# A graph layer and a two-expert feed-forward on one core: a GpSimd clear, a root and a one-row product moved within the second stage

## The chip, the cores and the metric

One core of a Trainium2 chip. The metric is the time of one execution on the device, in microseconds (us). Engines are named as in the profile: PE is TensorE, DVE is VectorE, ACT is ScalarE, POOL is GpSimd, SP is SyncE.

## What is computed

The kernel computes two layers over 3125 nodes of 256 features with 50000 edges. The stage that the change touches is the feed-forward of layer 0 ("f0"): one routing decision for all nodes, two experts out of eight, and both experts applied to every node.

```python
xf = layernorm(x)                                   # 3125 x 256
logits = mean(xf, axis=0) @ Wr + br                 # 8 numbers
rw = softmax(softmax(logits) * scale(capacity))
top_w, top_i = top_k(rw, 2); top_w = softmax(top_w)
h = gelu(xf @ W1[e] + b1[e])                        # for the two chosen e
out = sum_e top_w[e] * (h @ W2[e] + b2[e])
x = x + layernorm(out + xf) * gamma + beta
# then the graph part of layer 1, which needs
deg = segment_sum(1, dst);  dinv = deg > 0 ? 1/sqrt(deg) : 0
agg = segment_sum(dinv[src] * dinv[dst] * xn[src], dst)
```

## The kernel before

Nodes are on partitions in 25 tiles of 128 (T); a chunk (CH) is 5 tiles, 640 nodes, and there are 5 chunks (NCH, NI). X is the running sum, MB the normalised rows, XNT their transpose, and ACC (part of the buffer `big`) the neighbour sums: two planes of features (KD) and one of degrees. Each engine runs its own list of instructions in order, and semaphores tie the lists; `stage_end` is a barrier of all five. The ends of the three stages are `stage_end(..., 1)` after the layer-0 graph and mixer part, `stage_end(..., 2)` after f0, and then layer 1.

Stage f0, from the first barrier on, engine by engine:

- POOL clears the two feature planes of ACC (L773), for the sums of layer 1. It then waits for `f0_brow` 2 and adds the bias row to MB in five chunks (L778), and then beta to X in five chunks (L783). Both add to the semaphore `x_beta`.
- PE multiplies the mean by the router's weights (L1293), spreads the two routing weights over the partitions (L1296), waits for the experts' weights (`w_f0`) and for `f0_brow` 1, and spreads the weighted bias row over the partitions into bank 2 of PSUM (L1301, the third `route_mm`). Then comes a hardware loop over the chunks: for each expert eight "up" units of four matmuls (L570, in `up_pe`), each of which needs a count of `f0_upfree`, and then five "down" tiles of eight matmuls (L1313), which need `f0_dfree`. The down tiles use banks 0 to 3, so the third of them writes bank 2; the up units use banks 4 to 7.
- DVE works out the routing in a chain of small operations (L1803 to L1823), asks ACT for three exponentials, releases SP through `routed`, and waits for the weights. It makes the weighted bias row (L1828, L1829: `f0_brow` 1), scales the second weights (L1833), waits for the third `route_mm`, copies the bias row out of PSUM (L1837: `f0_brow` 2), and then takes the degrees through a diagonal and a reduction (L1841, L1842), a comparison (L1844) and a maximum (L1845). For the square root it asks ACT; a reciprocal (L1846) and a product (L1847) follow. Only behind that stands `sem_inc(f0_dfree, U)`, without which no down tile starts. Then DVE adds each down tile to MB (L1869) and does the norm of each chunk (L597 to L1859).
- ACT does the three exponentials (L994), the root of the degrees (`root_of`, L374), then `sem_inc(f0_upfree, 4)`, without which no up unit starts, waits for the weights, and evicts the up units through Gelu (L579). From the second chunk on it does the norm's root, the scaled rows and the table rows of the chunk before.
- SP loads the chosen experts' weights after `routed`, and writes the table of layer 1 (L686) as chunks come ready. After the second barrier and the table's landing POOL gathers rows of that table by 392 indirect transfers (L414).

Of the kernel before, what the change touches and what calls it, by code (L numbers as in the profile page):

```python
# [47 lines left out]
D = 256  # L48
KD = D // P
# [4 lines left out]
NI = T // U  # L54
# [61 lines left out]
NCH = NP // CH  # L116
# [63 lines left out]
def bass_gps_kernel(nc, A, out):  # L180

    with ExitStack() as ctx:
        def sb(name, shape, dt=F32):
            return ctx.enter_context(nc.sbuf_tensor(name, shape, dt))
# [3 lines left out]
        def S(name):  # L188

            if name not in semaphores:  # L190
                semaphores[name] = ctx.enter_context(nc.semaphore(name))
            return semaphores[name]
# [6 lines left out]
        ACC = big[:, KD * NP:KD * NP + (KD + 1) * NA].rearrange("p (k n) -> p k n", k=KD + 1)  # L199
# [3 lines left out]
        ones = sb("ones", [P, P])  # L203
# [29 lines left out]
        dinvc = sb("dinvc", [P, T])  # L233
# [3 lines left out]
        PS = ctx.enter_context(nc.psum_tensor("PS", [P, 8, 512], F32))  # L237
# [5 lines left out]
        def areas(*sizes, start=0):  # L243
            at, found = start, []
            for n in sizes:
                found.append(work[:, at:at + n])
                at += n
            assert at <= NWORK, at
            return found

        def v3(ap, b):
# [29 lines left out]
        f0w1_, f0w2_, f0h_, f0b1_, f0row_, gb0_ = areas(  # L281
            TOPK * KD * F0, TOPK * 4 * D, TOPK * 4 * CH, TOPK * 4, 3 * D, 2 * D, start=GATHER)
# [65 lines left out]
        def stage_end(eng, k):  # L348

            eng.drain().then_inc(S("stages"), 1)  # L350
            eng.wait_ge(S("stages"), 5 * k)
# [4 lines left out]
        def tile_of(ap, t):  # L356
            return ap[:, ds(t, 1), :].rearrange("p a b -> p (a b)")
# [14 lines left out]
        def root_of(fn, ap, scale=1.0):  # L372
            fn.take()
            fn.give(nc.scalar.activation(ap, ap, ACT.Sqrt, scale=scale))  # L374
# [143 lines left out]
        def slot(u):  # L518

            return PS[:, u % 4, 0:D]  # L520

        def slot_free(t, u):


            return t + 1 + {0: 4, 4: 1}.get(u, 0)
# [37 lines left out]
        def up_pe(pe, s, c, weights, rhs, at0, units):  # L563

            for m, w in enumerate(weights):
                for h in range(2):
                    n = m * 2 + h
                    pe.wait_ge(S(s + "_upfree"), at0 + n + 1)
                    for k in range(KD):
                        ins = nc.tensor.matmul(PS[:, 4 + n % 4, 0:HALF], w[k], rhs(k, c * CH + h * HALF),  # L570
                                               start=k == 0, stop=k == KD - 1)
                    ins.then_inc(S(s + "_up"), 1)

        def up_act(act, s, c, units, at0, func, bias, into):
            for m in range(units // 2):
                for h in range(2):
                    n = m * 2 + h
                    act.wait_ge(S(s + "_up"), at0 + n + 1)
                    nc.scalar.activation(into(m)[:, h * HALF:(h + 1) * HALF], PS[:, 4 + n % 4, 0:HALF], func,  # L579
                                         bias=bias(m)).then_inc(S(s + "_upfree"), 1)  # L580

        def epilogue_act(act, base, i):

            act.wait_ge(S("ln_var"), base + i + 1)
            nc.scalar.activation(rs5[:, :], rs5[:, :], ACT.Sqrt).then_inc(S("ln_root"), 1)
            act.wait_ge(S("ln_scale"), base + i + 1)
            act.sem_inc(S("seen"), 1)
            for u in range(U):
                ins = nc.scalar.activation(tile_of(MB, i * U + u), tile_of(MB, i * U + u), ACT.Identity,
                                           bias=nm5[:, u:u + 1], scale=rs5[:, u:u + 1])  # L590
            ins.then_inc(S("mbn"), 1)

        def chunk_stats(v, ch, i):

            v.sem_inc(S("seen"), 1)
            for u in range(U):
                ins = nc.vector.bn_stats(st5[:, u, :], tile_of(MB, i * U + u))  # L597
            ch(ins)
            v.sem_inc(S("seen"), 1)
            for u in range(U):  # L600
                ins = nc.vector.bn_aggr(mv5[:, u, :], st5[:, u, :])
            ch(ins)

        def chunk_var(v):

            nc.vector.tensor_scalar(rs5[:, :], mv5[:, :, 1], 1e-5, None, ALU.add).then_inc(S("ln_var"), 1)
# [129 lines left out]
        def _(pool):  # L736
# [33 lines left out]
            read_rows(pool, 0, xn_dram)  # L770
            stage_end(pool, 1)

            nc.gpsimd.memset(ACC[:, 0:KD, :], 0.0)  # L773

            pool.wait_ge(S("f0_brow"), 2)
            with pool.Fori(0, NI) as i:
                mb = MB[:, ds(i * U, U), :]
# [3 lines left out]
            with pool.Fori(0, NI) as i:  # L781
                xx = X[:, ds(i * U, U), :]
                nc.gpsimd.tensor_tensor(xx, xx, gb0[:, 1:2, :].to_broadcast((P, U, D)), ALU.add)\  # L783
                    .then_inc(S("x_beta"), 1)
            stage_end(pool, 2)
            pool.wait_ge(S("l1_table"), 16 * NI)
            before_pool(pool, 1, xs_dram)
# [50 lines left out]
        def _(act):  # L838
            fn = Asked(act, S("asked"), S("answered"))
# [151 lines left out]
            for k in range(TOPK + 1):  # L991
                fn.take()
                n = E0 if k < 2 else 1
                fn.give(nc.scalar.activation(r0[0:1, 2, 0:n], r0[0:1, 1, 0:n], ACT.Exp))  # L994
            root_of(fn, dinvc[:, :])
            nc.scalar.sem_inc(S("f0_upfree"), 4)  # L996
            act.wait_ge(S("w_f0"), 16 * 8)

            def f0_up(c):
                act.wait_ge(S("f0_dn"), c * U + U)  # L1000
                for e in range(TOPK):
                    up_act(act, "f0", c, 8, c * 16 + 8 * e, ACT.Gelu,
                           lambda m: f0b1_[:, 4 * e + m:4 * e + m + 1], lambda m: f0h[:, e, m, :])

            def table_rows(c):
                root_of(fn, rs[:, c * U:(c + 1) * U])
                act.wait_ge(S("norms"), c + 1)
                for t in range(c * U, (c + 1) * U):
                    nc.scalar.activation(MB[:, t, :], X[:, t, :], ACT.Identity, bias=sc[:, 1, t:t + 1],
                                         scale=sc[:, 0, t:t + 1]).then_inc(S("ln_mb_act"), 1)  # L1010

            for c in range(NCH):
                f0_up(c)
                if c > 0:
                    epilogue_act(act, NI + NPART, c - 1)
                    table_rows(c - 1)
# [96 lines left out]
        def _(pe):  # L1113
# [178 lines left out]
            for k in range(KD):  # L1292
# [4 lines left out]
                .then_inc(S("route_mm"), 1)  # L1297
            nc.tensor.sem_inc(S("f0_dn"), U)
            pe.wait_ge(S("w_f0"), 16 * 8)
            pe.wait_ge(S("f0_brow"), 1)  # L1300
            nc.tensor.matmul(PS[:, 2, 0:D], ones[0:1, :], f0row_[0:1, 2 * D:3 * D], start=True, stop=True)\  # L1301
                .then_inc(S("route_mm"), 1)
            with pe.Fori(0, NCH) as c:
                for e in range(TOPK):
                    up_pe(pe, "f0", c, [[f0w1[:, e, k, m * P:(m + 1) * P] for k in range(KD)] for m in range(4)],
                          lambda k, at: XNT[:, k, ds(at, HALF)], c * 16 + 8 * e, 8)
                pe.wait_ge(S("f0_upfree"), c * 16 + 16 + 4)
                pe.wait_ge(S("f0_w2s"), 1)
                for u in range(U):
                    pe.wait_ge(S("f0_dfree"), slot_free(c * U + u, u))  # L1310
                    for e in range(TOPK):
                        for k in range(4):
                            ins = nc.tensor.matmul(slot(u), f0h[:, e, k, u * P:(u + 1) * P], f0w2[:, e, k, :],  # L1313
                                                   start=(e, k) == (0, 0), stop=(e, k) == (TOPK - 1, 3))
                    ins.then_inc(S("f0_dn"), 1)
# [24 lines left out]
            for c in range(-(-T // 4)):  # L1340
                if c >= 2:
# [3 lines left out]
                                 start=True, stop=True).then_inc(S("dinv_mm"), 1)  # L1345
# [88 lines left out]
            for c in range(TOPK * NI):  # L1434
                pe.wait_ge(S("f1_high"), c + 1)
                pe.wait_ge(S("f1_both"), c + 1)
                for u in range(U):
                    ins = nc.tensor.matmul(PS[:, 7, 0:2 * NTILE], lows[:, c % 2, u, :],
                                           both[:, c % 2, u, :, :].rearrange("p a n -> p (a n)"),
                                           start=(c, u) == (0, 0), stop=(c, u) == (TOPK * NI - 1, U - 1))  # L1440
# [51 lines left out]
        def _(v):  # L1492
            ch = Chain(v, S("dve"))
            fn = Asked(v, S("asked"), S("answered"))
# [366 lines left out]

            nc.vector.sem_inc(S("f0_dfree"), U)
            v.wait_ge(S("w_f0n"), 32)
            v.wait_ge(S("x_beta"), NI)
            for c in range(NCH):
                for u in range(U):
                    t = c * U + u
                    v.wait_ge(S("f0_dn"), t + 1 + U)
                    nc.vector.tensor_tensor(tile_of(MB, t), tile_of(MB, t), slot(u), ALU.add)\  # L1869
                        .then_inc(S("f0_dfree"), 1)  # L1870
                v.wait_ge(S("f0_dfree"), c * U + 2 * U)
                v.wait_ge(S("x_beta"), NI + c + 1)
                chunk_stats(v, ch, c)
                chunk_var(v)
                chunk_scale(v, ch, NI + NPART, c)
                v.wait_ge(S("mbn"), c + 1)
                chunk_add(v, ch, c, gb0, False)
                table_norms(c)
# [362 lines left out]
```

## Time and profile before

| | |
|---|---|
| median of 3 runs | 1777.71 us (1771.54 to 1782.69) |
| the profiled execution, its own time | 1775.96 us |
| its span in the trace | 1774.2 us |
| mean granted clock of PE | 0.889 of full speed |
| busy: PE, DVE, ACT, POOL | 1462.5, 984.1, 634.0, 996.4 us |
| stage f0, from barrier to barrier | about 631 to 863 us of the span |

The profile is of one execution. Times inside it count from the start of the span. Busy time is an average over three stages with different limits, so the stretch of f0 has to be read by itself.

### The profile page before, as it was taken

How to read it: one execution, taken by the hardware profiler on the slowest of the kernel's cores; microseconds unless marked ns; L12 is line 12 of the kernel's file. 1: busy time of each engine (PE TensorE's matmuls, PEld its weight loads, DVE VectorE, ACT ScalarE, POOL GpSimd, SP SyncE). 2: the span in 40 equal slices, each digit the busy share in tenths (PEclk: the TensorE clock that was granted, in tenths of full speed). 3: DMA queues.
4: the chain of work that ended last, by engine and by line, in shares of the span. 5: the costliest groups of instructions: out<-in, count | busy, mean ns of one | idle time of the engine just before them, and what ended most of it. 6: DMA issues, size and time to landing. Idle time of an engine off the chain costs nothing.

```text
span 1774.2 us, 28734 instructions
## 1 busy us (share of the span) xinstructions
PE 1462.5 (82%) x9858; PEld 1343.6 (76%) x9858; DVE 984.1 (55%) x2927; ACT 634.0 (36%) x1814; POOL 996.4 (56%) x970
## 2 busy tenths in 40 slices
PE   1999999989898619999589899899888449999950
PEld 1889988988788507777388899889888349999950
DVE  8338778887979751223577763323332473333337
ACT  2445564655564422454422112212111103333322
POOL 3657777767676334000377777777776334555513
PEclk9999999999999759999778779889998669999985
DMA  6323333333232110000333334434343651222243
GB/s 211 110 81 99 99 100 98 103 88 101 79 97 77 48 60 1 15 15 15 121 103 104 104 93 120 120 106 120 105 121 99 235 178 63 73 67 69 70 150 103
DMA packets 87206, 169.33 MB, mean 95 GB/s; under 512 B 20304, under 2 KB 49275, under 8 KB 87070
## 3 DMA queue, kind: packets, MB, share of 16 engines
q0 software_dynamic: 43776, 119.60, 22.8%
q1 hardware_dynamic: 42945, 47.39, 8.1%
q8 instruction: 77, 1.26, 0.3%
q10 hardware_dynamic: 348, 0.60, 0.1%
q14 instruction: 60, 0.48, 0.1%
HBM read 145.82 MB, written 21.70 MB: 94 GB/s over the span
## 4 chain that ended last, share of the span: by engine, by line
PE 63%; DVE 23%; issue 4%; ACT 4%; POOL 1%; DMA 1%; DVEq 1%; SPq 0%; POOLq 0%; ACTq 0%
PE PS L427 16%; PE PS L1458 7%; PE PS L1470 6%; PE PS L1356 5%; PE PS L570 5%; PE PS L1313 5%; PE PS L1374 5%; DVE work L1642 3%; DVE work L1742 2%; PE PS L1189 2%; PE PS L1224 1%; PE PS L1149 1%; DVE big L440 1%; POOL work L414 1%; DVEq L438 1%
## 5 line engine op out<-in xcount | busy, mean ns | idle before, releaser
L414 POOL DMA_INDIRECT work<-xs_table,tables x392 | 383.3, 978 | 300.8 <-issue 298.1
L414 POOL DMA_INDIRECT work<-xn_table,tables x392 | 399.1, 1018 | 182.5 <-issue 136.8
L427 PE MATMUL PS<-work 128*128 128x80 f32 x3136 | 427.5, 296 | 43.4 <-issue 23.1
L427 PEld LDWEIGHTS PS<-work 128*128 128x128 f32 x3136 | 414.5, 212 | 52.6 <-issue 30.0
L440 DVE TENSOR_TENSOR big<-big,PS 128x240 f32 (+1 forms) x196 | 71.0, 362 | 279.1 <-PE PS L427 179.1
L877 ACT ACTIVATE work<-work,tables 128x80 f32<-128x80 bf16 x392 | 109.1, 352 | 137.3 <-DVE work L1742 137.0
L1044 ACT ACTIVATE work<-PS,work 128x128 f32<-128x128 f32 x200 | 56.1, 373 | 225.3 <-PE PS L1356 225.1
L1089 ACT ACTIVATE work<-PS,f0r 128x128 f32<-128x128 f32 x256 | 73.0, 368 | 156.6 <-PE PS L1458 156.6
L1458 PEld LDWEIGHTS PS<-tables,work 128*128 128x128 f32 x1024 | 122.1, 196 | 2.7 <-issue 1.1
L1458 PE MATMUL PS<-tables,work 128*128 128x128 f32 x1024 | 122.4, 279 | 0.7 <-DVE work L2147 0.7
L1470 PE MATMUL PS<-work 128*128 x512 | 119.4, 379 | 0.0
L1356 PE MATMUL PS<-work 128*128 128x128 f32 x800 | 106.5, 297 | 1.7 <-DVE work L1930 1.7
L1356 PEld LDWEIGHTS PS<-work 128*128 128x128 f32 x800 | 104.1, 214 | 1.9 <-DVE work L1930 1.9
L823 POOL DMA_INDIRECT expert_rows<-tables,zeros x64 | 63.1, 986 | 72.8 <-DVE tables L2158 63.2
L1470 PEld LDWEIGHTS PS<-work 128*128 128x128 f32 x512 | 92.3, 190 | 14.2
L570 PE MATMUL PS<-big,work 128*128 x320 | 89.5, 442 | 12.6 <-ACTq L996 12.6
L817 POOL DMA_INDIRECT work<-token_rows,zeros x64 | 62.6, 978 | 61.2 <-PE PS L1448 47.6
L1374 PE MATMUL PS<-work 128*128 128x256 f32 x400 | 94.7, 382 | 1.8 <-ACT work L1044 1.8
L570 PEld LDWEIGHTS PS<-big,work 128*128 128x128 f32 x320 | 62.1, 195 | 39.1 <-issue 15.1
L1313 PE MATMUL PS<-work 128*128 128x256 f32 x400 | 87.6, 380 | 3.5 <-ACT work L579 3.5
L1313 PEld LDWEIGHTS PS<-work 128*128 128x128 f32 x400 | 75.6, 190 | 16.1 <-issue 6.0
L1642 DVE RECIPROCAL work<-work 128x512 f32<-128x512 f32 x25 | 83.8, 3354 | 0.9
(413 smaller groups left out, 2479.1 us busy)
## 6 DMA issues: line engine op xcount, KB each, us to landing
big<-in_f_w SPq DMA_DIRECT2D x1, 8192.0 KB, 25.6
work<-in_f_w SPq DMA_DIRECT2D x1, 8192.0 KB, 34.8
work<-expert_rows SPq DMA_DIRECT2D x5, 1280.0 KB, 11.6
work<-xn_table,tables POOLq DMA_INDIRECT x392
work<-xs_table,tables POOLq DMA_INDIRECT x392
xn_table<-MB SPq DMA_DIRECT2D x5, 640.0 KB, 3.3
xs_table<-MB SPq DMA_DIRECT2D x5, 640.0 KB, 3.3
token_rows<-MB SPq DMA_DIRECT2D x5, 640.0 KB, 4.1
```

The lines of the kernel that those rows point to most:

```text
L414: nc.gpsimd.indirect_dma_start(out=gath[:, g % B, j, :], out_offset=None, in_=dram, in_offset=bass.IndirectOffsetOnAxis(ap=idx[:, GR - 1 - ...
L427: ins = nc.tensor.matmul(PS[:, 5 + g % 2, k * W:(k + 1) * W], gath[:, g % B, j, k * P:(k + 1) * P], oh[:, g % RINGS[layer], j, :], start=j ...
L440: nc.vector.tensor_tensor(into, into, v3(PS[:, 5 + g % 2, 0:planes * W], W), ALU.add).then_inc(S("added"), 1)
L570: ins = nc.tensor.matmul(PS[:, 4 + n % 4, 0:HALF], w[k], rhs(k, c * CH + h * HALF), start=k == 0, stop=k == KD - 1)
L877: ins = nc.scalar.activation(oh[:, g % RINGS[0], j, :], oh16[:, g % RINGS[0], j, :], ACT.Copy, scale=ewt[:, GR - 1 - g, j:j + 1])
L1089: ins = nc.scalar.activation(ht[:, n % 2, m, :], PS[:, 2 + n % 2, m * P:(m + 1) * P], ACT.Relu, bias=b1s[:, n % 2, m:m + 1])
L1313: ins = nc.tensor.matmul(slot(u), f0h[:, e, k, u * P:(u + 1) * P], f0w2[:, e, k, :], start=(e, k) == (0, 0), stop=(e, k) == (TOPK - 1, 3))
L1356: ins = nc.tensor.matmul(up_slot(m), g1w1[:, k, m * P:(m + 1) * P], agg[:, o % 3, k, :], start=k == 0, stop=k == KD - 1)
L1374: ins = nc.tensor.matmul(down_slot(event), g1h[:, o % 2, m, :], g1w2[:, m, :], start=m == 0, stop=m == 7)
L1458: ins = nc.tensor.matmul(PS[:, 2 + n % 2, m * P:(m + 1) * P], w1s[:, n % 2, j, m * P:(m + 1) * P], xt[:, n % 2, j, :], start=j == 0, stop= ...
L1470: ins = nc.tensor.matmul(PS[:, 6 + n % 2, 0:D], ht[:, n % 2, m, :], e_w2[:, ds(e, 1), m, :].rearrange("p a f -> p (a f)"), start=False, st ...
L1642: ch(nc.vector.reciprocal(r, r))
```

## The change

The clear of ACC goes behind the two series of additions on POOL. The root of the degrees goes behind the first chunk's up units on ACT, so that `sem_inc(f0_upfree, 4)` directly follows the exponentials. The spreading of the bias row goes between the two experts of the first chunk on PE, and for that PE's hardware loop over the chunks is written out five times. DVE waits for one count of `x_beta` per chunk in place of all five ahead of the first.

```diff
@@ POOL
-            nc.gpsimd.memset(ACC[:, 0:KD, :], 0.0)
-
             pool.wait_ge(S("f0_brow"), 2)
             with pool.Fori(0, NI) as i:
...
                 nc.gpsimd.tensor_tensor(xx, xx, gb0[:, 1:2, :].to_broadcast((P, U, D)), ALU.add)\
                     .then_inc(S("x_beta"), 1)
+            nc.gpsimd.memset(ACC[:, 0:KD, :], 0.0)
             stage_end(pool, 2)
@@ ACT
-            root_of(fn, dinvc[:, :])
             nc.scalar.sem_inc(S("f0_upfree"), 4)
             act.wait_ge(S("w_f0"), 16 * 8)
...
             for c in range(NCH):
                 f0_up(c)
+                if c == 0:
+                    root_of(fn, dinvc[:, :])
                 if c > 0:
@@ PE
             pe.wait_ge(S("w_f0"), 16 * 8)
-            pe.wait_ge(S("f0_brow"), 1)
-            nc.tensor.matmul(PS[:, 2, 0:D], ones[0:1, :], f0row_[0:1, 2 * D:3 * D], start=True, stop=True)\
-                .then_inc(S("route_mm"), 1)
-            with pe.Fori(0, NCH) as c:
+            for c in range(NCH):
                 for e in range(TOPK):
+                    if (c, e) == (0, 1):
+                        pe.wait_ge(S("f0_brow"), 1)
+                        nc.tensor.matmul(PS[:, 2, 0:D], ones[0:1, :], f0row_[0:1, 2 * D:3 * D], start=True, stop=True)\
+                            .then_inc(S("route_mm"), 1)
                     up_pe(pe, "f0", c, ...
@@ DVE
-            v.wait_ge(S("x_beta"), NI)
             for c in range(NCH):
+                v.wait_ge(S("x_beta"), c + 1)
                 for u in range(U):
```

## Rows read from the trace of the kernel before

**Rows 1.** The page: the engines' shares of the chain that ended last.

```profile
PE 63%; DVE 23%; issue 4%; ACT 4%; POOL 1%; DMA 1%; DVEq 1%; SPq 0%; POOLq 0%; ACTq 0%
```

**Rows 2.** Busy time by stretch: us, busy of each engine, PE's granted clock, DMA.

```profile
654.50:667.00 12.50, 0.01 (x1) 0.02 (x1) 12.16 (x5) 0.17 (x1) 11.46 (x4) 0.50 0.00 1
```

**Rows 3.** Timeline, routing: start, us, engine, line, operation, count [idle before, releaser].

```profile
630.98 5.64 POOL L773 MEMSET big<- 128x6656 f32 x1 [34.76 <-DVEq L350]
...
631.68 4.96 DVE L1807 TENSOR_SCALAR f0r<-f0r 1x8 f32<-1x8 f32 x1
...
639.86 0.22 DVE L1807 TENSOR_SCALAR f0r<-f0r 1x8 f32<-1x8 f32 x1
...
652.20 0.34 DVE L1828 TENSOR_SCALAR work<-work,f0r 1x256 f32<-1x256 f32 x1 [8.95 <-DMA work<-in_f_b]
...
653.20 1.19 PE L1301 MATMUL PS<-work,ones 1*128 1x256 f32 x2 [10.14 <-DVE work L1829]
654.53 0.42 DVE L1837 COPY work<-PS 128x256 f32<-128x256 f32 x1 [0.15 <-PE PS L1301]
```

**Rows 4.** Timeline, the degrees' chain on DVE and ACT, and POOL's second additions.

```profile
654.87 3.48 DVE L1841 TENSOR_TENSOR work<-big,ident 128x3200 f32<-128x3200 f32 x1
...
661.91 2.05 DVE L1844 TENSOR_SCALAR sc<-dinvc 128x25 f32<-128x25 f32 x1
663.99 2.80 DVE L1845 TENSOR_SCALAR dinvc<-dinvc 128x25 f32<-128x25 f32 x1
666.83 0.23 ACT L374 ACTIVATE dinvc<-dinvc 128x25 f32<-128x25 f32 x1 [23.71 <-DVE dinvc L1845]
...
667.43 2.21 DVE L1847 TENSOR_TENSOR dinvc<-dinvc,sc 128x25 f32<-128x25 f32 x1
...
672.40 14.28 POOL L783 TENSOR_TENSOR X<-X,work 128x1280 f32 x5
```

**Rows 5.** Timeline of POOL alone: three of the five additions of L778, one by one.

```profile
655.54 5.55 POOL L778 TENSOR_TENSOR MB<-MB,work 128x1280 f32 x1 [18.91 <-DVE work L1837]
...
663.88 2.87 POOL L778 TENSOR_TENSOR MB<-MB,work 128x1280 f32 x1
...
669.56 2.89 POOL L778 TENSOR_TENSOR MB<-MB,work 128x1280 f32 x1
```

**Rows 6.** Timeline, PE and ACT in the first three chunks.

```profile
666.99 19.95 PE L570 MATMUL PS<-big,work 128*128 x64 [12.60 <-ACTq L996]
...
678.36 0.53 ACT L579 ACTIVATE work<-PS,work 128x320 f32<-128x320 f32 x1 [0.55 <-PE PS L570]
...
686.98 0.53 ACT L579 ACTIVATE work<-PS,work 128x320 f32<-128x320 f32 x1 [0.55 <-PE PS L570]
...
687.64 17.53 PE L1313 MATMUL PS<-work 128*128 128x256 f32 x80 [0.70 <-ACT work L579]
...
705.01 17.39 PE L570 MATMUL PS<-big,work 128*128 x64
...
740.46 17.39 PE L570 MATMUL PS<-big,work 128*128 x64
...
741.78 1.28 ACT L579 ACT_TABLE_LOAD   x1 [4.98 <-PE PS L570]
```

**Rows 7.** Waits between 687 and 850 us: waiter, releaser, us in total, times, longest.

```profile
DVE rs L611 <- ACT rs L585: 64.7, 4, 16.2
```

**Rows 8.** Busy time by stretch, where PE's granted clock changes; columns as in rows 2.

```profile
671.00:672.00 1.00, 1.00 (x4) 0.61 (x3) 0.00 (x0) 0.75 (x2) 1.00 (x1) 0.51 0.00 0
...
846.00:848.00 2.00, 0.99 (x5) 0.54 (x3) 0.80 (x3) 0.00 (x0) 0.00 (x0) 1.00 0.01 4
...
849.00:850.00 1.00, 0.00 (x0) 0.00 (x0) 0.82 (x8) 0.00 (x0) 0.00 (x0) 0.74 0.00 0
```

**Rows 9.** PE's waits from 870 us to the end.

```profile
PE PS L427 <- issue: 21.1, 15, 3.0
```

**Rows 10.** Busy time in the gathering stretch of layer 1; columns as in rows 2.

```profile
867.00:1357.00 490.00, 449.07 (x3036) 426.57 (x3035) 235.46 (x862) 111.22 (x319) 372.84 (x381) 0.87 0.38 113
```

## The prediction

> **What bounds the kernel now.** I read the page first: PE holds 63% of the chain that ended last, DVE 23% [rows 1]. That is an average. The change touches only stage f0, so the views that matter are the timeline of that stage and the table of stretches with the granted clock. In f0 three things follow each other. First a routing chain of tiny DVE and ACT operations, which ends in the release of SP's loads. Then the loads themselves, which land at 652.20 us, when DVE's L1828 starts [rows 3]. Then the five chunks, in which PE hardly idles. Between loads and chunks the reader should see a hole: from 654.5 to 667.0 us PE has 0.01 us of work and DVE 12.16 us [rows 2]. The first up matmul starts at 666.99 after an idle of 12.60 us whose releaser is ACT's queue at L996, which is the line of `sem_inc(f0_upfree, 4)` [rows 6]. That line stands behind the root L374, which runs at 666.83 because DVE's degree chain asks for it only when L1845 ends [rows 4]. So PE has data from 652.2 us on and waits for a root that it does not need.
>
> **The clear on POOL.** The memset runs from 630.98 to 636.62 us. DVE's first L1807, on eight numbers of one partition, starts at 631.68 and takes 4.96 us, so it ends at 636.64, just behind the memset; the same instruction eight microseconds later takes 0.22 us [rows 3]. The memset holds it, and the whole routing chain, the loads and all after them wait. With POOL idle it should take 0.22: the gain is 4.96 - 0.22 = 4.74 us, all of it on the path, since SP's loads wait for `routed`. The weights then land at 652.20 - 4.74 = 647.46 us. In the new place the memset follows L783. Its price there is bounded by 0 and 5.64 us; I take 0, because it will run while DVE works on the end of chunk 0, and there DVE waits up to 16.2 us at L611 for ACT in each of the first four chunks [rows 7]. If that cover were gone it would cost up to 5.64 us.
>
> **The root behind the first chunk.** PE now waits only for the weights, and starts its up units at about 647.5 us, 19.5 earlier than 666.99 [rows 6]. The clock is at its lower level (0.50, that is 1.2 GHz) before and after, so the slow beginning that makes the first group 19.95 us long in place of 17.39 stays as it is [rows 6, 8]. ACT's sixteen evictions end at 686.98 + 0.53 - 19.5 = 668.0 us [rows 6]. The root then needs a table load of 1.28 us and the next chunk's Gelu another one. The second is free: the third chunk has such a load ahead of its first eviction (741.78 us) and its PE group takes 17.39 us, just as the second chunk's without it [rows 6].
>
> **The bias row behind the first expert.** This is the part where the gain is partly given back. The matmul L1301 is now queued behind eight up units on PE. Before, the eighth eviction starts at 678.36 us, so PE is through with the first expert at about 678.3 [rows 6]; now at 678.3 - 19.5 = 658.8. The two passes of L1301 at full clock take an estimated 0.44 us of PE (L1313 has the same 256 columns and takes 17.53 / 80 = 0.22 each [rows 6]), and DVE's copy L1837 starts at about 659.5. Behind that wait everything on DVE is queued: L1837, the degree chain, and `sem_inc(f0_dfree, U)`, without which no down tile starts. Before, from the start of L1837 (654.53) to the end of L1847 (669.64) took 15.11 us [rows 3, 4]. Does it shrink? No: L1844, L1845 and L1847, on 25 elements, take 2.05, 2.80 and 2.21 us, and end at 663.96, 666.79 and 669.64, each 0.07 or 0.08 us behind the start of the next of POOL's additions (663.88 and 669.56 are shown) [rows 4, 5]. DVE waits in each case for the end of the running POOL instruction. The additions are released by L1837 and start 1.01 us behind its start, so this pattern moves along with the chain. The chain is thus again 15.1 us long and ends at 674.6. The root cannot spoil it: DVE asks at 659.5 + 12.26 = 671.8, ACT is free since 668.4, and even with the table load behind the wait the root ends at 673.3, so L1847 starts at about 673.7, still ahead of the end of the same POOL addition at 674.5.
>
> The new order of events: the up units of chunk 0 end at 668.0 + 0.44 = 668.4, but the first down tile waits for `f0_dfree` until about 674.7 us. PE idles 6.3 us. Before, the first down tile started at 687.64 [rows 6]: the lead is 12.9 us.
>
> **The clock after the new hole.** At the end of f0 PE has 0.99 us of work between 846 and 848, so it stops at 847.0, and the granted clock falls to the lower level inside the stretch 849 to 850 (0.74 in the mean) [rows 8], so an idle of 6.3 us is long enough for it to fall. After the start at 666.99 it came back at the very end of the stretch 671 to 672 (0.51 in the mean), 5.0 us later [rows 8], and the group took 19.95 - 17.39 = 2.56 us more [rows 6]. I take 2.5 us for the down tiles. The bounds are 0 (the clock stays) and 3.
>
> **The small rest.** Written out, the PE loop issues the same matmuls; I take 0, with bounds below. The wait for one count of `x_beta` per chunk: the fifth addition of L778 ends at 659.5 + 1.0 + 16.9 = 677.4 us, ahead of the first finished down tile at about 679, so neither form of the wait costs anything. L783's first addition ends by 680.3, and DVE needs it at 695. The memset ends at 659.5 + 1.0 + 16.9 + 14.3 + 5.6 = 697.3, long before the barrier at 853.
>
> **The sum.** Lead at the first down tile 12.9 us (4.74 of it by the clear), less 2.5 us for the clock: 10.4 us. From there every chunk is bound by PE as before (17.53 + 17.39 us and 0.7), and the end of the stage moves by the same 10.4. Is it lost later? The stage behind is a gather that starts when the table has landed, and POOL's indirect transfers pace it: 372.84 us busy of 490.00, one transfer every 490 / 392 = 1.25 us [rows 10]. PE's clock there has little effect on the length, so the shift is kept. Against the profiled execution's own time: 1775.96 - 10.4 = 1765.6 us. That execution lies 1.75 us under the median of the runs shown; from the median the sum gives 1767.3, and I forecast 1767. A difference of 1% (17.8 us) is about what a measurement of this kernel can tell from no change, so the likeliest case lies inside it.
>
> **A page on the shared interface.** The additions of POOL and the DVE operations with two inputs meet in rows 4 and 5: L1841, with two inputs and 3200 elements, takes 3.48 us (1.09 ns an element), while POOL's first addition takes 5.55 in place of 2.88. There it is POOL that waits. The Trainium skill, "GPSIMD Engine Reference", section "Key points", says that GpSimd shares its SBUF interfaces with VectorE and that DVE instructions in a two-port mode or with two SBUF inputs contend. By that rule L1841 could as well be the one that waits, when an addition is already running. The trace agrees for the short operations (2.05 to 2.80 us) and shows the long one winning. If L1841 lost, the chain would end up to one addition of 2.87 us later, and the sum would be 7.5 us by an estimate; the third rival has that time without the page.
>
> **The rivals.**
> - The degree chain does not bind: DVE's three short operations are not held this time, 6.5 us less, and `f0_dfree` is there at 668.1. Then no hole and no cold clock: 19.5 - 0.4 = 19.1, less up to 2 for a chain that just misses; 17 to 19 us, 1759 to 1761. Against it: the additions keep their distance to L1837. Chance 0.08.
> - The hole stays but the clock doesn't fall in it: 12.9 us, 1765. Chance 0.08.
> - The chain gets longer: a DVE operation misses the end of its POOL addition and waits for one more (2.87 us [rows 5]), at worst two: gains of 7.5 or 4.7 us, 1770 to 1773. It decides if L1847 starts after 674.5, that is if the root comes 0.8 us later than I have it. Chance 0.12.
> - The clear moved does nothing, because L1807 was slow for another reason: gain 10.4 - 4.7 = 5.7, 1772. Against it speaks the common end at 636.6. Chance 0.03.
> - Slower than before: the written-out loop makes PE's queue stall at the borders of its parts. Written-out PE work elsewhere has 15 idles put down to issue, 1.4 us in the mean and 3.0 at most [rows 9]. Ten borders in f0 (five chunks, up and down) would cost 14 us at the mean, +3.6 net: 1781; at the longest 30 us: 1797. It decides from 10.4 / 10 = 1.04 us a border. For it: PE's list in this stage gets some five times longer. Against it: those 15 idles can also be unseen waits for rows, as they lie in the gather. Chance 0.06.
>
> **How the numbers follow.** The rivals hold 0.37, which leaves 0.63 for the likeliest case. The range has to reach the first and the third rival: 1759 below and 1773 above, and a median moves by some 2 us between runs that spread from 1771.5 to 1782.7; so 1757 to 1775. Faster by over 1% needs 17.8 us or more: most of the first rival and a little of the second with a lucky median, 0.10. Slower by over 1% is only the far end of the last rival: 0.03. The rest, 0.87, is within 1%.
>
> **What would show it.** In the changed profile: the first L1807 at 0.2 us and the loads' landing 4.7 us earlier; the first L570 within 0.3 us of that landing; L1301 some 11.3 us behind the first L570; L1844, L1845 and L1847 still at 2 to 3 us; an idle of about 6 us before the first L1313, put down to DVE; and a first L1313 group of about 20 us in place of 17.5, at a granted clock of 0.50 in its first 5 us. I am wrong if that idle is absent or over 9 us, if the later L570 groups leave 17.4 us, or if the gather starts less than 9 us earlier.

## The result: 0.55% faster, and the profile after

Over 20 runs each, before took 1780.7 us in the median (1771.54 to 1782.91) and the changed kernel 1769.38 us (1759.76 to 1774.36). The ratio is 0.9945, with a 95% interval of 0.9933 to 0.9958: 9.8 us (7.5 to 11.9) at the level of before. The plain difference of the two medians, 11.3 us, lies inside that interval. The profiled execution of the changed kernel took 1762.19 us, its span is 1760.4 us.

Single spans are a poor yardstick here. The same unchanged code ahead of the first barrier took 629 to 644 us in the profiles below, and layer 1, behind the second, 904 to 911 us. So each stage f0 is measured from its own start, SP's load of gamma just behind the first barrier, to DVE's first instruction behind the second. Before, that is 863.30 - 630.95 = 232.35 us; after, 854.29 - 632.30 = 221.99 us. The difference is 10.36 us.

The timeline of the changed kernel, from the start of the stage to the first down tiles (start, us, engine, line, operation, idle before and its releaser):

```profile
632.30 0.33 SPq L635 DMA_DIRECT2D work<-in_f_gamma  x1
...
633.04 0.22 DVE L1808 TENSOR_SCALAR f0r<-f0r 1x8 f32<-1x8 f32 x1
...
648.98 11.47 PE L570 MATMUL PS<-big,work 128*128 128x320 f32 x32 [9.31 <-DMA work<-in_f_b]
649.03 0.34 DVE L1829 TENSOR_SCALAR work<-work,f0r 1x256 f32<-1x256 f32 x1 [9.17 <-DMA work<-in_f_b]
...
660.37 0.69 PE L1304 MATMUL PS<-work,ones 1*128 1x256 f32 x2
...
661.00 8.88 PE L570 MATMUL PS<-big,work 128*128 128x320 f32 x32
661.11 0.42 DVE L1838 COPY work<-PS 128x256 f32<-128x256 f32 x1 [9.90 <-PE PS L1304]
...
668.49 2.08 DVE L1845 TENSOR_SCALAR sc<-dinvc 128x25 f32<-128x25 f32 x1
...
670.46 1.28 ACT L374 ACT_TABLE_LOAD   x1
670.60 2.80 DVE L1846 TENSOR_SCALAR dinvc<-dinvc 128x25 f32<-128x25 f32 x1
673.44 0.23 ACT L374 ACTIVATE dinvc<-dinvc 128x25 f32<-128x25 f32 x1 [1.69 <-DVE dinvc L1846]
...
674.04 2.20 DVE L1848 TENSOR_TENSOR dinvc<-dinvc,sc 128x25 f32<-128x25 f32 x1
...
676.45 20.02 PE L1314 MATMUL PS<-work 128*128 128x256 f32 x80 [6.57 <-DVEq L1863]
```

The old 4.96 us of the first subtraction [rows 3] are 0.22 us (L1808). PE's first up matmul is now released by the loads and no longer by ACT's queue [rows 6]. L1304 sits between the two halves of the up group. The three short DVE operations are as slow as before [rows 4], and the last row shows the new hole: 6.57 us of idle PE, released by DVE's queue at L1863, the line of `sem_inc(f0_dfree, U)`. Its group takes 20.02 us, against 17.53 [rows 6].

POOL's additions in the changed kernel, one by one:

```profile
662.18 5.50 POOL L776 TENSOR_TENSOR MB<-MB,work 128x1280 f32 x1 [63.46 <-DVE work L1838]
...
667.64 2.89 POOL L776 TENSOR_TENSOR MB<-MB,work 128x1280 f32 x1
...
670.49 2.88 POOL L776 TENSOR_TENSOR MB<-MB,work 128x1280 f32 x1
```

L1845 ends at 670.57, as the addition that starts at 667.64 gives way to the one at 670.49: the pattern of [rows 5] has moved along with the chain.

The stretches around the hole (us, busy of PE, PEld, DVE, ACT, POOL, PE's granted clock, DMA):

```profile
672.00:674.00 2.00, 0.00 (x0) 0.00 (x0) 1.71 (x2) 0.23 (x1) 2.00 (x2) 1.00 0.00 0
674.00:675.00 1.00, 0.00 (x0) 0.00 (x0) 0.97 (x2) 0.00 (x0) 1.00 (x1) 0.86 0.00 0
675.00:676.40 1.40, 0.00 (x0) 0.00 (x0) 1.25 (x1) 0.00 (x0) 1.40 (x2) 0.50 0.00 0
...
681.00:682.00 1.00, 1.00 (x5) 0.86 (x4) 0.00 (x0) 0.00 (x0) 1.00 (x2) 0.73 0.00 0
682.00:683.00 1.00, 1.00 (x7) 0.87 (x6) 0.20 (x1) 0.00 (x0) 1.00 (x1) 1.00 0.00 0
```

PE stopped at 669.9. The granted clock fell to 0.50 (1.2 GHz) at about 674.7, inside the hole, and came back at about 681.5, 5 us after the down tiles had started; [rows 8] show the same of the start at 666.99.

The later chunks, and the waits between 680 and 845 us:

```profile
731.68 17.39 PE L570 MATMUL PS<-big,work 128*128 128x320 f32 x64
...
749.69 17.53 PE L1314 MATMUL PS<-work 128*128 128x256 f32 x80 [0.62 <-ACT work L579]
```

```profile
DVE rs L611 <- ACT rs L585: 65.0, 5, 16.2
```

Groups of chunk two and on have their old lengths; only the wait at the border is 0.62 us in place of 0.70. The clear now runs from 693.22 to 698.88, while DVE mostly waits for down tiles. DVE's wait for ACT at L611, which stands behind it, is as long as ever [rows 7]: nothing was late because of the clear, and 16.2 us were left in which a delay would have vanished.

### The profile page after: what moved, and what is told of

Same layout as the page of the kernel before. It is cut to its first block, busy times and chain, and to the rows that moved or that the text cites. A ratio compares the mean times of both kernels' runs of the same rounds, so it can differ in the third digit from the quotient of the medians.

```text
span 1760.4 us, 28599 instructions
## 1 busy us (share of the span) xinstructions
PE 1464.9 (83%) x9858; PEld 1344.9 (76%) x9858; DVE 979.0 (56%) x2927; ACT 635.7 (36%) x1815; POOL 999.9 (57%) x970
## 4 chain that ended last, share of the span: by engine, by line
PE 66%; DVE 22%; issue 4%; ACT 4%; DVEq 1%; DMA 1%; POOL 0%; SPq 0%; POOLq 0%; ACTq 0%
PE PS L427 17%; PE PS L1459 7%; PE PS L1471 6%; PE PS L1357 6%; PE PS L1314 5%; PE PS L1375 5%; PE PS L570 5%; DVE work L1643 3%; PE PS L1189 2%; DVE work L1743 2%; PE PS L1224 1%; PE PS L1149 1%; DVE big L440 1%; PE PS L1201 1%; DVEq L438 1%
## 5 line engine op out<-in xcount | busy, mean ns | idle before, releaser
L414 POOL DMA_INDIRECT work<-xs_table,tables x392 | 382.3, 975 | 279.5 <-issue 278.0
L414 POOL DMA_INDIRECT work<-xn_table,tables x392 | 403.2, 1029 | 180.8 <-issue 136.5
L427 PE MATMUL PS<-work 128*128 128x80 f32 x3136 | 427.2, 296 | 45.5 <-issue 20.0
L427 PEld LDWEIGHTS PS<-work 128*128 128x128 f32 x3136 | 414.5, 212 | 54.5 <-issue 25.1
L570 PE MATMUL PS<-big,work 128*128 128x320 f32 x320 | 89.9, 442 | 9.3 <-DMA work<-in_f_b 9.3
```

What stands on the lines that cost most here:

```text
L414: nc.gpsimd.indirect_dma_start(out=gath[:, g % B, j, :], out_offset=None, in_=dram, in_offset=bass.IndirectOffsetOnAxis(ap=idx[:, GR - 1 - ...
L427: ins = nc.tensor.matmul(PS[:, 5 + g % 2, k * W:(k + 1) * W], gath[:, g % B, j, k * P:(k + 1) * P], oh[:, g % RINGS[layer], j, :], start=j ...
```

## The experiments

All were compared with the kernel before in turns on the same chip. "Stage" is the length of f0 as defined above; "hole" is PE's idle time ahead of the first down tile; "first down group" is the length of its 80 matmul records.

| kernel | ratio to before (95%) | stage, us | hole, us | first down group, us |
|---|---|---|---|---|
| before | 1 | 232.35 | 0.70 | 17.53 |
| the change | 0.9945 (0.9933 to 0.9958) | 221.99 | 6.57 | 20.02 |
| e1_clear_only | 0.9961 (0.9943 to 0.9980) | 227.52 | 0.70 | 17.53 |
| e2_clear_back | 0.9957 (0.9937 to 0.9977) | 225.68 | 6.57 | 19.70 |
| e3_release_early | 0.9894 (0.9866 to 0.9922) | 213.22 | 0.62 | 17.53 |
| e4_pool_later | 0.9904 (0.9878 to 0.9931) | 215.81 | 2.87 | 17.50 |
| e5_row_first | 0.9928 (0.9903 to 0.9952) | 221.23 | 5.20 | 20.50 |
| e6_row_first_loop | 0.9925 (0.9898 to 0.9953) | 221.65 | 3.54 | 20.46 |
| e7_release_row_first | 0.9886 (0.9863 to 0.9909) | 214.78 | 0.62 | 17.54 |
| e8_filled_hole | 0.9906 (0.9885 to 0.9927) | 219.35 | 0.44 | 17.54 |
| e9_no_clear | 0.9949 (0.9927 to 0.9972) | 221.74 | 6.58 | 19.92 |
| e10_release_loop | 0.9894 (0.9866 to 0.9921) | 215.39 | 0.70 | 17.53 |

The intervals of the single experiments are 7 to 10 us wide (that of the change 4), so the stage has to tell kernels apart that differ by less. It comes from one profile for each kernel, and it has a spread of its own: the same first 32 up records, which start at the low clock, took 10.38 to 11.57 us, and the loads landed 16.6 to 17.5 us into the stage wherever the clear had been moved. Differences of 1 us between stages say little.

**e1: the clear alone.** The kernel before with

```diff
-            nc.gpsimd.memset(ACC[:, 0:KD, :], 0.0)
-
             pool.wait_ge(S("f0_brow"), 2)
...
                     .then_inc(S("x_beta"), 1)
+            nc.gpsimd.memset(ACC[:, 0:KD, :], 0.0)
             stage_end(pool, 2)
```

> The kernel before with the clear of the neighbour sums moved behind the two series of additions, and nothing else. Theory (the clear holds DVE's first L1807 until it ends): that instruction takes 0.22 us in place of 4.96, the loads land 4.5 to 4.7 us earlier after the barrier, and the time falls by 4.6 us, ratio to before 0.9974. Rival (L1807 was slow for another reason, for instance the first use of an instruction): it stays near 5 us and the ratio is 1.000.

Measured: ratio 0.9961, stage 4.83 us shorter. The timeline of this kernel:

```profile
629.44 0.33 SPq L635 DMA_DIRECT2D work<-in_f_gamma  x1
...
630.17 0.22 DVE L1806 TENSOR_SCALAR f0r<-f0r 1x8 f32<-1x8 f32 x1
...
646.37 0.34 DVE L1827 TENSOR_SCALAR work<-work,f0r 1x256 f32<-1x256 f32 x1 [9.37 <-DMA work<-in_f_b]
```

The weights land 16.93 us into the stage in place of 21.25, and the subtraction takes 0.22 us. The clear did hold it. The landing gained 4.32 us, a little less than the 4.5 to 4.7 expected; the other 0.5 us of the stage come from the first up group, where the clock rose earlier (19.43 us in place of 19.95), which the theory does not cover.

**e2: the root and the bias row alone.** The changed kernel with the memset back ahead of `pool.wait_ge(S("f0_brow"), 2)`.

> The changed kernel with the clear put back in its old place ahead of the additions. Theory: the two parts add up, so this one keeps the gain of the root and the bias row alone, 10.4 - 4.6 = 5.8 us against before, ratio 0.9967, with the same hole of 6 to 7 us on PE ahead of the first down tile. Rival (the parts are not additive, as the hole would swallow part of an earlier start): a gain of 9 us or more, ratio 0.995.

Measured: ratio 0.9957, stage 6.67 us shorter than before. Its first down group starts behind the same hole:

```profile
638.08 4.96 DVE L1808 TENSOR_SCALAR f0r<-f0r 1x8 f32<-1x8 f32 x1
...
658.66 10.83 PE L570 MATMUL PS<-big,work 128*128 128x320 f32 x32 [9.21 <-DMA work<-in_f_b]
...
685.49 19.70 PE L1314 MATMUL PS<-work 128*128 128x256 f32 x80 [6.57 <-DVEq L1863]
```

The 4.96 us are back. The two parts give 4.83 + 6.67 = 11.5 us, 1.1 more than together. Of that 0.64 is the first expert's group, which takes 10.83 us here and 11.47 in the changed kernel, with the same 32 records and an earlier rise of the clock, and 0.52 is the shorter first group of e1. Without these two the parts add up, and by the stage the rival's 9 us and more did not come.

**e3: the release ahead of the degree chain.**

```diff
             nc.vector.tensor_copy(f0row_[:, 0:D], PS[:, 2, 0:D]).then_inc(S("f0_brow"), 1)
+            v.wait_ge(S("f0_brow"), 2)
+            nc.vector.sem_inc(S("f0_dfree"), U)
...
-            nc.vector.sem_inc(S("f0_dfree"), U)
             v.wait_ge(S("w_f0n"), 32)
```

> The changed kernel with f0_dfree released right behind the copy of the bias row out of PSUM (L1838), ahead of the degree chain. Theory (the hole of 6.57 us on PE is made by the place of that release and the cold clock behind it by the hole): the first down tile starts some 0.6 us after the last up unit, its group takes 17.5 us in place of 20.0, and the time falls by 6.0 + 2.5 = 8.5 us against the changed kernel, about 18.3 against before, ratio 0.9897. Rival one (the hole goes, the clock's cost stays): 6.0 us, ratio 0.991. Rival two (DVE, still in its chain until 676 us, becomes late for the down tiles and holds PE there): under 2 us.

Measured: ratio 0.9894, stage 19.13 us under before and 8.77 under the changed kernel (8.5 expected). The hole is 5.95 us shorter and the first down group 2.49; the loads landed 0.74 us later in the stage, and a first expert's group of 10.38 us in place of 11.47 made up for that. The timeline:

```profile
664.86 8.88 PE L570 MATMUL PS<-big,work 128*128 128x320 f32 x32
...
674.36 17.53 PE L1314 MATMUL PS<-work 128*128 128x256 f32 x80 [0.62 <-ACT work L579]
...
678.16 2.22 DVE L1850 TENSOR_TENSOR dinvc<-dinvc,sc 128x25 f32<-128x25 f32 x1
...
694.88 8.16 DVE L606 TENSOR_SCALAR rs<-mv 128x5 f32<-128x5 f32 x1
...
697.37 5.63 POOL L783 MEMSET big<- 128x6656 f32 x1
...
711.24 0.19 DVE L611 RECIPROCAL rs<-rs 128x5 f32<-128x5 f32 x1 [8.20 <-ACT rs L585]
```

The down tiles start 0.62 us behind the up units while DVE is still in its chain until 680.4, and PE is not held for it: the group takes its 17.53 us. What made the hole was the place of one `sem_inc`: the down tiles need the copy out of PSUM bank 2, and not the degrees behind it.

The last three lines show what the clear can do in its new place. Here the down tiles are earlier against POOL's work, and DVE's L606, on 5 columns, takes 8.16 us where it takes 0.17 in the changed kernel: it is held to the end of the last addition and then through the whole memset, which ends at 703.00, 0.04 us before L606 does. DVE's wait at L611 shrinks from 16.2 to 8.20 us by it, so the stage loses nothing. In the changed kernel the clear meets no operation that it holds; here it is free only because of that wait.

**e4: POOL's additions behind the degree chain.**

```diff
-            pool.wait_ge(S("f0_brow"), 2)
+            pool.wait_ge(S("f0_dfree"), U)
```

> The changed kernel with POOL's additions waiting for the end of the degree chain (f0_dfree) in place of the bias row's copy. Theory (DVE's L1845, L1846 and L1848 are held by POOL's running addition): they take 0.15 to 0.25 us each in place of 2.08, 2.80 and 2.20, and the chain then waits for ACT, which is through with chunk 0 and the table load at about 671.7 on the changed kernel's scale; the first down tile starts 3.7 us earlier. If the hole of 3 us is short enough for the clock to stay, 2.5 us more: 3.7 to 6.2 us under the changed kernel, ratio to before 0.991 to 0.9925. Rival (these operations are slow by themselves on this buffer): no difference to the changed kernel, ratio 0.9945.

Measured: ratio 0.9904, stage 6.18 us under the changed kernel, the upper end of what was expected. Timeline and one stretch:

```profile
671.07 0.18 DVE L1845 TENSOR_SCALAR sc<-dinvc 128x25 f32<-128x25 f32 x1
671.28 0.18 DVE L1846 TENSOR_SCALAR dinvc<-dinvc 128x25 f32<-128x25 f32 x1
...
674.34 0.23 ACT L374 ACTIVATE dinvc<-dinvc 128x25 f32<-128x25 f32 x1
...
674.94 0.19 DVE L1848 TENSOR_TENSOR dinvc<-dinvc,sc 128x25 f32<-128x25 f32 x1
675.33 17.50 PE L1314 MATMUL PS<-work 128*128 128x256 f32 x80 [2.87 <-DVEq L1863]
```

```profile
674.00:676.00 2.00, 0.67 (x3) 0.65 (x4) 0.50 (x2) 0.55 (x2) 0.17 (x1) 1.00 0.00 0
```

With POOL idle the three operations take 0.18, 0.18 and 0.19 us in place of 2.08, 2.80 and 2.20: 6.5 us of holding. The chain then waits for ACT (root at 674.34). The hole is 2.87 us and the granted clock stays at 1.00 through it. That is one profile; elsewhere the clock fell as early as 2.5 us after PE's last matmul (see the last section), so that it always stays up through such a hole is not shown.

**e5 and e6: the bias row first, written out and in the loop.** e5 is the changed kernel with

```diff
             pe.wait_ge(S("w_f0"), 16 * 8)
+            pe.wait_ge(S("f0_brow"), 1)
+            nc.tensor.matmul(PS[:, 2, 0:D], ones[0:1, :], f0row_[0:1, 2 * D:3 * D], start=True, stop=True)\
+                .then_inc(S("route_mm"), 1)
             for c in range(NCH):
                 for e in range(TOPK):
-                    if (c, e) == (0, 1):
...
```

and e6 has `with pe.Fori(0, NCH) as c:` besides.

> The changed kernel with the spreading of the bias row back ahead of all up units, the loop still written out. The up units start some 2.1 us later than in the changed kernel, as PE waits for the weighted row and two cold passes. Theory (the degree chain ends with ACT's root, which is queued behind the first chunk's evictions and a table load, and its last product waits for the end of a POOL addition): the first down tile starts only about 1.1 us earlier than in the changed kernel although the chain starts 10 us earlier, and the hole is under 4 us; 1.1 us, or 3.6 if the clock stays up. Ratio to before 0.9925 to 0.994. Rival (the place of the bias row alone makes the hole): no hole, the first down tile 4 us earlier and no cold clock, 6.5 us under the changed kernel, ratio 0.991.

> As e5_row_first, but with PE's hardware loop over the chunks kept. Theory (writing the loop out costs and gains nothing): the same time as e5_row_first within 0.5 us, perhaps 0.1 us more at each border. Rival (the written-out list stalls at its borders): this one is 5 us or more faster than e5_row_first.

Measured: ratios 0.9928 and 0.9925, stages 221.23 and 221.65 us. The first down tiles of e5 and, below, of e6:

```profile
661.98 2.82 DVE L1845 TENSOR_SCALAR dinvc<-dinvc 128x25 f32<-128x25 f32 x1
...
673.04 0.23 ACT L374 ACTIVATE dinvc<-dinvc 128x25 f32<-128x25 f32 x1
...
673.65 2.52 DVE L1847 TENSOR_TENSOR dinvc<-dinvc,sc 128x25 f32<-128x25 f32 x1
...
676.37 20.50 PE L1313 MATMUL PS<-work 128*128 128x256 f32 x80 [5.20 <-DVEq L1862]
```

```profile
684.90 0.23 ACT L374 ACTIVATE dinvc<-dinvc 128x25 f32<-128x25 f32 x1
...
685.51 0.94 DVE L1847 TENSOR_TENSOR dinvc<-dinvc,sc 128x25 f32<-128x25 f32 x1
...
724.94 17.53 PE L1313 MATMUL PS<-work 128*128 128x256 f32 x80 [0.70 <-ACT work L579]
```

In e5 DVE asks for the root at 664.8 and gets it at 673.04, behind ACT's evictions. The chain starts 10 us earlier and the first down tile only 1.24 us (42.91 us into the stage, after 44.15). The 4 us that I had set as the bound of the hole were too few: it is 5.20, because the last product was held for 2.52 us and the up group ran 18.89 us. So it is not the place of the bias row that makes the hole; with either place the degree chain ends at nearly the same time (1.2 us apart), once held by PE's order and once by ACT's. The cold first down groups, 20.50 and 20.46 us, also cost more than in the changed kernel. e6's last product met the end of an addition sooner and took 0.94. Writing the loop out is worth 0.62 against 0.70 us at the border of each of the four later chunks, about 0.3 us in all, and costs nothing that shows: the stall of the slower rival did not appear.

**e7 and e10: the early release with the bias row first.** e7 is e5 with the release of e3. e10 is the kernel before with the clear and the root moved, the waits for `x_beta` by chunk and the early release, but the bias row first and the loop kept: the same as e6 with the release of e3.

> e5_row_first with f0_dfree released right behind the copy of the bias row, so neither the place of the row nor the degree chain can hold the down tiles. Theory: no hole; the first down tile starts 2.1 - 0.45 us later than in e3_release_early, since the up units start later, so 6.8 us under the changed kernel, 16.6 under before, ratio 0.9907. Rival (what remains is set by DVE's chain): more than e3_release_early gains, since the chain starts 10 us earlier here.

> The kernel before with three edits: the clear behind the additions, the root behind the first chunk's up units, and f0_dfree released right behind the copy of the bias row (with the wait for x_beta by chunk); the bias row stays ahead of all up units and PE keeps its hardware loop. Theory: the stage between the barriers is 0.4 us longer than in e7_release_row_first, 215.2 us, 17.2 us under before, ratio 0.989. Rival (the loop keeps PE from starting early): over 3 us slower than e7_release_row_first.

Measured: ratios 0.9886 and 0.9894, stages 214.78 and 215.39 us; no hole in either. Both beat the changed kernel, whose interval begins at 0.9933, and among e3, e7 and e10 the runs can't tell. By the stage e3 is shorter by 1.6 and 2.2 us, which is not much more than the spread of one profile. e10 has the least to change: it keeps PE's loop.

**e8: the hole filled.**

```diff
                 pe.wait_ge(S("f0_w2s"), 1)
+                if c == 0:
+                    for _ in range(12):
+                        nc.tensor.matmul(PS[:, 1, 0:D], ident[:, :], XNT[:, 0, 0:D], start=True, stop=True)
```

> The changed kernel with 12 matmuls more (a product of the identity with 256 columns into a bank that is not in use) behind the up units of chunk 0, about 5.3 us of PE in the hole; their result is not used. Theory (the first down group takes 20.0 us in place of 17.5 because PE stood idle and its granted clock fell): the group takes 17.5 us and the time falls by 2.5 us against the changed kernel, ratio to before 0.993. Rival (the slow group is due to something else, as operands shared with POOL's additions): the group stays at 20 us and the time is that of the changed kernel, ratio 0.9945.

Measured: ratio 0.9906, stage 2.64 us under the changed kernel. Timeline and one stretch:

```profile
673.40 5.45 PE L1312 MATMUL PS<-big,ident 128*128 128x256 f32 x24 [0.62 <-ACT work L579]
...
679.29 17.54 PE L1317 MATMUL PS<-work 128*128 128x256 f32 x80 [0.44 <-DVEq L1866]
```

```profile
679.00:684.00 5.00, 4.71 (x22) 4.18 (x23) 0.60 (x2) 0.00 (x0) 5.00 (x3) 1.00 0.00 0
```

Useless work keeps the clock at 1.00 and the group at 17.54 us, while POOL's additions run as before. Of the 2.64 us, 2.48 are the first down group. They are the price of the clock alone, since POOL and DVE work beside the group as before. The ratio suggests somewhat more, but its interval reaches to 0.9927, where the stage puts it.

**e9: no clear at all.** The line of the memset is left out.

> The changed kernel without the clear of the neighbour sums' two feature planes between the layers (left out: layer 1 then adds onto the sums of layer 0). Theory (the clear in its new place, under the down tiles of chunk 0, costs nothing): the stage between the barriers is 222.0 us as in the changed kernel, ratio to before 0.9945. Rival (POOL's clear holds a DVE operation that PE or ACT waits for): up to 5.6 us less, ratio 0.991.

Measured: ratio 0.9949, stage 221.74 us, 0.25 under the changed kernel, of which 0.1 us is the shorter first down group. In its new place the clear costs nothing that shows.

## Why the prediction was right, point by point

Up to the first down tile the events came in the forecast order and by the forecast waits. That the sum came out within 0.1 us is partly luck, as the terms show, and the reason given for keeping the gain to the end was not borne out.

- **What bounds.** PE waited for `sem_inc(f0_upfree, 4)` behind a root that it does not need. After the change PE's first up matmul is released by the loads (9.31 us, DMA).
- **The clear: 4.74 us.** SP's first load of weights is issued 12.45 us into the stage before (643.40 - 630.95) and 7.72 after (640.02 - 632.30): 4.73 us. The landing gained 4.52, as the loads themselves took 0.2 us longer. That small term was not in the sum. The zero for the clear's new place stands (e9).
- **The start of the up units** came 19.36 us earlier in the stage (16.68 for 36.04); 19.5 was forecast.
- **The bias row.** DVE's copy starts 12.13 us behind the first up matmul (12.0 forecast). The chain took 661.11 to 676.24, 15.13 us, with the holding by POOL unchanged (15.11 forecast). e4 shows that this holding is 6.5 us of it, e3 that only the place of the release ties PE to it. The table load that the prediction allowed for behind ACT's wait ran ahead of it (670.46, the root at 673.44), so L1848 started 2.1 us before the end of its addition, as in the kernel before, and not 0.8.
- **The hole: 6.3 forecast, 6.57 measured.** For PE's end the prediction took that of ACT's last eviction (668.0); by its own rows PE ends its up units at 666.99 + 19.95 - 19.5 = 667.4, 0.6 us sooner, and the hole would have been 6.8. PE's end does not enter the sum. **The clock: 2.5 forecast, 20.02 - 17.53 = 2.49 measured**, and e8 shows that it is the clock. To hit it this closely was luck: the same group behind a cold start took 19.70 (e2) to 20.50 us (e5), which is a cost of 2.2 to 3.0.
- **The lead at the first down tile: 12.9 forecast, 12.54 measured** (44.15 us into the stage for 56.69). **The loop: 0 forecast.** It gave 0.08 us at each of four borders, 0.3 in the stage, and this made up for most of the 0.4 that the lead was short.
- **The wait for `x_beta`: 0 forecast.** The fifth addition ended at 679.04 and DVE took the first down tile at 682.80, so neither form of the wait could bind. No run has this part alone.
- **The sum: 10.4 forecast for the stage, 10.36 measured,** and 9.8 (7.5 to 11.9) in the comparison of whole runs. The forecast of 1767 us was counted from a median of 1777.71; in the comparison before had 1780.7, and the changed kernel 1769.4.
- **Kept to the end: yes, but the reason given for it was not borne out.** The first gather of layer 1 starts 226.9 us behind the start of the stage, for 237.4 before, and from there to the last one it is 500.6 us for 501.5. The prediction had POOL's transfers pace this stretch. In the kernel before, the chain of work that ended last runs through PE there (L427 34.3%, L1356 18.6%, L1374 16.5%; POOL's L414 3.5%), and PE is busy for 449.07 of 490.00 us [rows 10]. What paces it is left open; for the sum it is enough that all of it starts earlier.

On the rivals: the first (no holding) asked for 17 to 19 us and left ACT's queue out: e4, with POOL out of the way, got 16.5 in the stage, as DVE waited 3.13 us for a root behind ACT's evictions and a table load. The second (the hole without the cold clock) is what e8 produces by hand. The third, one more POOL addition, did not occur, and e5 and e6 show how the end of an addition decides over the last product: 2.52 and 0.94 us for the same instruction. The Trainium skill, "GPSIMD Engine Reference", section "Key points", says that VectorE instructions in a two-port mode or with two SBUF inputs contend with GpSimd. The trace agrees: the long operation of the chain (L1842 now) took 3.48 us again, and POOL's first addition, which started 0.73 us after it, took 5.50. L1845 and L1846 read one buffer each and were held all the same; the trace does not show their mode. Whether the long operation wins or only the one that starts first, no run here separates.

What also stays open is why the stage ahead of the first barrier varies by 14 us between profiles of the same code (629.4 to 643.5). In the slowest, POOL waited 61.2 us for PE in it, against 45.7 in the profile of before; which of PE's stretches is longer was not followed up. With the 7 us by which layer 1 varies, it is large enough for the 11 to 15 us by which single runs of one kernel spread; run by run this was not followed up.

## What to carry to other kernels

Look at what a semaphore really guards: a `sem_inc` placed behind a chain in program order makes its waiters wait for the whole chain, and moving one work item ahead of PE may only expose the next such release (here `f0_upfree`, then `f0_dfree`). When a step is moved later on one engine, follow the in-order queue of every engine that waits for it, and price the hole that appears twice: its length, and the matmuls behind it at half clock. A long GpSimd instruction beside a latency chain of tiny VectorE operations can add up to its own length, and once more that of its follower, to each operation that it holds; put it where VectorE waits anyway, and see that the wait is still there after the next change.

## What the runs showed of the hardware

- A GpSimd memset of 6656 columns held a VectorE subtraction on 8 numbers of one partition for 4.7 us (4.96 against 0.22), and an addition of 1280 columns held operations on 25 columns until it ended (2.08, 2.80, 2.20 against 0.18, 0.18, 0.19). One held operation waited for two GpSimd instructions in a row (e3, L606: 8.16 us).
- In these rows the kind of the VectorE instruction decided whether it was held, and not its size. Held were TENSOR_SCALAR, by the memset and by additions, and the product L1848, which reads two buffers, by additions. Not held were RECIPROCAL (0.32 us beside a running addition and 0.32 in e4 without one), TENSOR_REDUCE (3.49 us in both), and, beside the memset in its new place, the addition of a down tile out of PSUM (L1870, 0.42) and BATCH_NORM_STATS2 (L597, 1.73). In the kernel before a reduction ran inside the memset, just ahead of the subtraction that was held:

```profile
631.50 0.15 DVE L1806 TENSOR_REDUCE f0r<-f0r 1x1 f32<-1x8 f32 x1
```

- A long two-input VectorE operation (3200 columns) took 3.48 us beside GpSimd's addition and 3.48 in e4 with GpSimd idle; the addition, which had started after it, took 5.50 us in place of 2.88.
- PE's granted clock stayed at 1.00 through an idle of 2.87 us (e4), and fell in idles of 3.54 (e6), 5.20 (e5) and 6.57 us. It fell about 4.8 us after PE had stopped in the changed kernel, 2.7 us after it in e6, and 2.5 us after it at the end of the stage before [rows 8]. It came back 3.1 (e3) to 5.5 us (e4) after the first up matmul, and the same 32 up records took 10.38 and 11.57 us there. So a cold start has a spread of about 1 us.
